# A Mamba scan with its B operand and its product kept in PSUM, and the product with C given wholly to GpSimd

## The diff under test

TensorE spreads B into one PSUM bank, from which VectorE reads it directly; ScalarE copies C only. The product u x B is made by VectorE alone, one 128x452 block at a time, into one of two PSUM banks, and the scan of that block reads it there. The product of block i+1 is issued ahead of the scan of block i. The product with C and the copy of the carry are GpSimd's alone, in two halves of 128x904. There are three buffers of states instead of two. TensorE accumulates a state's products two steps later.

```diff
-        psB, psC = psY, psM
+        psX, psB, psC = psY, psM[0], psM[1]
```

GpSimd:

```diff
-                    mul(dBx[n % 2][:, VB:DB, :], u[:, VB:DB, :], every(Bs[n % 4]), ALU.mult).then_inc(m_db, 1)
...
-                    mul(hC[n % 2][:, VB:DB, :], hS[n % 2][:, VB:DB, :], every(Cs[n % 4]), ALU.mult).then_inc(m_hcp, 1)
+                    for half in range(2):
+                        pool.wait_ge(m_scan, c * (DB * DS) + (n * DB + (half + 1) * HD))
+                        i = slice(half * HD, (half + 1) * HD)
+                        ins = nc.gpsimd.tensor_tensor(hC[n % 2][:, i, :], hS[n % HR][:, i, :], c_of_n, ALU.mult)
+                        if half == 0:
+                            continue
+                        ins.then_inc(m_hc, 1)
+                    nc.gpsimd.tensor_copy(carry[:, n * DB:(n + 1) * DB], hS[n % HR][:, :, MW - 1]).then_inc(m_carry, 1)
```

TensorE:

```diff
+                    pe.wait_ge(m_bu, c * DS + n)
+                    nc.tensor.matmul(psB[:, 0:MW], ident[0:48, DR + n:DR + n + 1].broadcast_to([48, P]),
+                                     dbcc[:, :], start=True, stop=True).then_inc(m_b, 1)
+                    pe.wait_ge(m_cs, c * DS + n)
+                    nc.tensor.matmul(psC[:, 0:MW], ident[0:48, DR + DS + n:DR + DS + n + 1].broadcast_to([48, P]),
+                                     dbcc[:, :], start=True, stop=True).then_inc(m_c, 1)
...
+                spread(0)
+                for n in range(DS):
+                    if n + 1 < DS:
+                        spread(n + 1)
+                    if n >= 2:
+                        accumulate(n - 2)
+                accumulate(DS - 2)
+                accumulate(DS - 1)
```

ScalarE:

```diff
-                    nc.scalar.activation(Bs[n % 4], psB[n % 2][:, 0:MW], ACT.Copy)
-                    nc.scalar.activation(Cs[n % 4], psC[n % 2][:, 0:MW], ACT.Copy).then_inc(m_bcs, 1)
+                    nc.scalar.activation(Cs[n % 4], psC[:, 0:MW], ACT.Copy).then_inc(m_cs, 1)
...
-                    act.wait_ge(m_hc, c * DS + (n + 1))
-                    for d in reversed(range(DB)):
+                    if n >= 2:
+                        act.wait_ge(m_scan, c * (DB * DS) + (n - 1) * DB)
+                    for d in range(DB):
```

VectorE:

```diff
-                    return fire(tt(dBx[n % 2][:, 0:VB, :], u[:, 0:VB, :], wide(Bs[n % 4], VB, MW), ALU.mult))
...
-                    nc.vector.tensor_copy(carry[:, n * DB:(n + 1) * DB], hS[n % 2][:, :, MW - 1])
...
-                    tt(hC[n % 2][:, 0:VB, :], hS[n % 2][:, 0:VB, :], wide(Cs[n % 4], VB, MW), ALU.mult).then_inc(m_hc, 1)
+                def times_b(n, d):
+                    if d == 0:
+                        dve.wait_ge(m_b, c * DS + (n + 1))
+                    if n * DB + d >= 2:
+                        dve.wait_ge(m_scan, c * (DB * DS) + (n * DB + d - 1))
+                    ins = tt(psX[d % 2][:, 0:MW], u[:, d, :], psB[:, 0:MW], ALU.mult)
+                    if d == DB - 1:
+                        ins.then_inc(m_bu, 1)
+                        return None
+                    return fire(ins)
+
+                def scan(n, d, made):
+                    if d == 0:
+                        dve.wait_ge(m_dA, c * DS + (n + 1))
+                        if n >= HR:
+                            dve.wait_ge(m_carry, c * DS + (n + 1 - HR))
+                    if made is None:
+                        dve.wait_ge(m_bu, c * DS + (n + 1))
+                    else:
+                        dve.wait_ge(m_chain, c * M_CHAIN + made)
+                    ins = nc.vector.tensor_tensor_scan(hS[n % HR][:, d, :], dA[n % 2][:, d, :], psX[d % 2][:, 0:MW],
+                                                       carry[:, n * DB + d:n * DB + d + 1], ALU.mult, ALU.add)
+                    ins.then_inc(m_scan, 1)
+
+                steps = [(n, d) for n in range(DS) for d in range(DB)]
+                made = [times_b(0, 0)]
+                for i, (n, d) in enumerate(steps):
+                    if i + 1 < len(steps):
+                        made.append(times_b(*steps[i + 1]))
+                    scan(n, d, made[i])
```

More of the change, by code:

```diff
@@ L26 @@
 TAPS = 4
-VB = 2
+HD = DB // 2
+HR = 3
 MW = 452
@@ L208, in build @@
         hC = [work[:, (2 + i) * q:(3 + i) * q].rearrange("p (d n) -> p d n", d=DB) for i in range(2)]
-        dBx0 = work[:, 4 * q:5 * q].rearrange("p (d n) -> p d n", d=DB)
+        poly = work[:, 4 * q:5 * q].rearrange("p (d n) -> p d n", d=DB)
         hS0 = work[:, 5 * q:6 * q].rearrange("p (d n) -> p d n", d=DB)
         free = wparts[:, :, :, :, :].rearrange("p s w q n -> p (s w q n)").bitcast(F32)
-        dBx = [dBx0, free[:, 0:q].rearrange("p (d n) -> p d n", d=DB)]
-        hS = [hS0, free[:, q:2 * q].rearrange("p (d n) -> p d n", d=DB)]
-        Bs, Cs = [[free[:, 2 * q + (2 * i + j) * MW:2 * q + (2 * i + j + 1) * MW] for i in range(4)] for j in range(2)]
+        hS = [hS0] + [free[:, i * q:(i + 1) * q].rearrange("p (d n) -> p d n", d=DB) for i in range(2)]
+        Cs = [free[:, 2 * q + i * MW:2 * q + (i + 1) * MW] for i in range(4)]
         dbc = row[0:48, 0:MN]
@@ L279, in build @@
         m_dA = sem("m_dA")
[L280 to L283, removed]
+        m_b = sem("m_b")
+        m_bu = sem("m_bu")
+        m_c = sem("m_c")
+        m_cs = sem("m_cs")
+        m_scan = sem("m_scan")
+        m_carry = sem("m_carry")
         m_hc = sem("m_hc")
-        m_hcp = sem("m_hcp")
         m_acc = sem("m_acc")
@@ L379, in _ @@
                 pool.dma_start(dst, a[key]).then_inc(mw_in, DMA)
[L381 to L389, removed]
-            with pool.Fori(0, NC) as c:
[L391 to L395, removed]
-                    mul(dBx[n % 2][:, VB:DB, :], u[:, VB:DB, :], every(Bs[n % 4]), ALU.mult).then_inc(m_db, 1)
-                pool.wait_ge(m_chain, c * M_CHAIN + (len(LOG1P) + 2))
-                times_b(0)
+            pool.sem_inc(m_hc, HR)
+            with pool.Fori(0, NC) as c:
                 for n in range(DS):
-                    if n + 1 < DS:
-                        times_b(n + 1)
-                    pool.wait_ge(m_h, c * DS + (n + 1))
+                    pool.wait_ge(m_cs, c * DS + (n + 1))
                     if n >= 2:
                         pool.wait_ge(m_acc, c * DS + (n - 1))
-                    mul(hC[n % 2][:, VB:DB, :], hS[n % 2][:, VB:DB, :], every(Cs[n % 4]), ALU.mult).then_inc(m_hcp, 1)
+                    c_of_n = Cs[n % 4].rearrange("p (o n) -> p o n", o=1).broadcast_to([P, HD, MW])
+                    for half in range(2):
[6 more added lines that the diff above has]
+                    nc.gpsimd.tensor_copy(carry[:, n * DB:(n + 1) * DB], hS[n % HR][:, :, MW - 1]).then_inc(m_carry, 1)
             pool.wait_ge(y_used, Y_BANKS + Y0["f2"])
@@ L631, in spread, with accumulate @@
                 def spread(n):
[L633 to L646, removed]
+                    pe.wait_ge(m_bu, c * DS + n)
[4 more added lines that the diff above has]
+                                     dbcc[:, :], start=True, stop=True).then_inc(m_c, 1)
+                def accumulate(n):
+                    pe.wait_ge(m_hc, c * DS + (n + 1 + HR))
                     for d in range(DB):
@@ L689, in _ @@
             act.sem_inc(h_used, H_BANKS)
-            act.sem_inc(m_bcs, 2)
             n_own = [0]
@@ L868, in _, with take_c @@
                     nc.scalar.activation(zg[:, d, :], psH[(i + DB + d) % H_BANKS][:, 0:MW], ACT.Silu).then_inc(h_used, 1)
-                def take_bc(n):
-                    act.wait_ge(m_bc, c * DS + (n + 1))
+                def take_c(n):
+                    act.wait_ge(m_c, c * DS + (n + 1))
                     if n >= 4:
-                        act.wait_ge(m_hc, c * DS + (n - 1))
-                        act.wait_ge(m_hcp, c * DS + (n - 1))
-                    nc.scalar.activation(Bs[n % 4], psB[n % 2][:, 0:MW], ACT.Copy)
-                    nc.scalar.activation(Cs[n % 4], psC[n % 2][:, 0:MW], ACT.Copy).then_inc(m_bcs, 1)
-                take_bc(0)
-                take_bc(1)
+                        act.wait_ge(m_hc, c * DS + (n - 3 + HR))
+                    nc.scalar.activation(Cs[n % 4], psC[:, 0:MW], ACT.Copy).then_inc(m_cs, 1)
+                take_c(0)
                 act.wait_ge(m_chain, c * M_CHAIN + (len(LOG1P) + 1))
                 for n in range(DS):
-                    if n + 2 < DS:
-                        take_bc(n + 2)
-                    act.wait_ge(m_hc, c * DS + (n + 1))
-                    for d in reversed(range(DB)):
+                    if n >= 2:
+                        act.wait_ge(m_scan, c * (DB * DS) + (n - 1) * DB)
+                    for d in range(DB):
                         last = nc.scalar.activation(dA[n % 2][:, d, :], delta[:, d, :], ACT.Exp, scale=mA3[:, n, d:d + 1])
                     last.then_inc(m_dA, 1)
+                    if n + 1 < DS:
+                        take_c(n + 1)
             n_own[0] += NC * DB
             act.wait_ge(m_y, NC + 1)
-            act.wait_ge(m_hcp, NC * DS + 2)
+            act.wait_ge(m_hc, NC * DS + HR)
```

(24 more changed lines are left out.)

## The computation

```python
dt  = dbc[..., :DT_RANK]
Bm  = dbc[..., DT_RANK:DT_RANK + D_STATE]
Cm  = dbc[..., DT_RANK + D_STATE:]
delta = jax.nn.softplus(dt @ dt_proj_w.T + dt_proj_b)
A   = -jnp.exp(A_log)
dA  = jnp.exp(jnp.einsum('bld,dn->bldn', delta, A))
dBx = (delta * xs)[..., None] * Bm[:, :, None, :]

def step(h, inp):
    dA_t, dBx_t, C_t = inp
    h = dA_t * h + dBx_t
    y = jnp.einsum('bdn,bn->bd', h, C_t)
    return (h, y)
```

## Where the time went without the edit

| | before |
|---|---|
| median of 3 runs | 2570.36 us |
| span of the profiled execution (its own time is not listed apart from the three) | 2566.1 us |
| PE, DVE, ACT, POOL busy over the span | 85%, 64%, 39%, 13% |
| VectorE busy in the first chunk's steps (1236 to 1403 us) | 158.54 of 167 us |
| GpSimd busy there | 89.81 us |
| granted TensorE clock there | 0.71 |
| wait for the last accumulation (L1362), three times | 11.9 us |
| first wait in a chunk for GpSimd's product with B | 2.04 us in the second chunk |

### Its profile

How to read it: one execution, slowest core, us unless ns; L and a number is a source line. 1 busy time by engine, 2 the same in 40 slices (tenths; PEclk the granted TensorE clock), 3 DMA queues, 4 the chain that set the end, 5 groups by cost and what they waited for, 6 DMA issues and landing times.

```text
span 2566.1 us, 31965 instructions
## 1 busy us (share of the span) xinstructions
PE 2169.3 (85%) x11952; PEld 1454.2 (57%) x11952; DVE 1635.0 (64%) x2144; ACT 1001.5 (39%) x1432; POOL 328.6 (13%) x136
## 2 busy tenths in 40 slices
PE   3989988999999999897575566576789989999998
PEld 2756656676777676673222222222467757676766
DVE  7565577644544445565899799799664665454443
ACT  1045541455544645314332432332231245455453
POOL 5020000000000000000354355255000000000000
PEclk7889999899999999997677677677898989999999
DMA  4001100111111111000000000000310011111110
GB/s 173 17 5 47 45 19 19 35 49 40 36 36 36 36 54 36 19 27 0 0 0 0 0 0 0 0 0 0 136 32 1 1 35 36 47 42 36 36 36 23
DMA packets 26281, 76.42 MB, mean 30 GB/s; under 512 B 6706, under 2 KB 11820, under 8 KB 25644
## 3 DMA queue, kind: packets, MB, share of 16 engines
q1 hardware_dynamic: 24700, 62.79, 7.4%
q0 software_dynamic: 1456, 11.81, 1.2%
HBM read 73.20 MB, written 1.39 MB: 29 GB/s over the span
## 4 chain that ended last, share of the span: by engine, by line
PE 61%; DVE 24%; issue 10%; ACT 3%; DMA 1%; POOL 0%; DVEq 0%; ACTq 0%; POOLq 0%
PE psH L470 24%; PE psY L485 24%; PE psY L522 8%; DVE wparts L1334 5%; DVE work L1334 5%; PE psY L534 2%; DVE work L1324 2%; DVE xn L962 1%; PE psM L452 1%; ACT xn L760 1%; PE psH L618 1%; DVE st L947 1%; ACT work L770 1%; DVE x L1081 1%; DVE work L1299 1%
## 5 line engine op out<-in xcount | busy, mean ns | idle before, releaser
L485 PE MATMUL psY<-wparts,work 128*128 128x256 f16 (+1 forms) x6072 | 685.2, 274 | 32.5 <-DVE x L1081 28.2
L470 PE MATMUL psH<-work,wparts 128*128 128x512 f16 (+1 forms) x3312 | 657.0, 359 | 13.0 <-issue 9.9
L485 PEld LDWEIGHTS psY<-wparts,work 128*128 128x128 f16 (+1 forms) x6072 | 599.8, 100 | 117.7 <-DVE x L1081 38.9
L760 ACT ACTIVATE xn<-psH,b 128x512 f32<-128x512 f32 (+1 forms) x552 | 341.6, 631 | 508.8 <-PE psH L470 502.3
L1063 DVE SCALAR_TENSOR_TENSOR work<-xn,work 128x1024 f16<-128x1024 f32 (+1 forms) x276 | 302.7, 1098 | 350.7 <-ACT work L770 349.8
L470 PEld LDWEIGHTS psH<-work,wparts 128*128 128x128 f16 x3312 | 327.5, 99 | 321.5 <-issue 34.0
L648 PE MATMUL psH<-work,ident 128*128 128x452 f32 x384 | 249.8, 818 | 184.1 <-DVE work L1359 184.1
L1081 DVE SCALAR_TENSOR_TENSOR x<-psY,gates_s,x 128x256 f32<-128x256 f32 (+1 forms) x308 | 147.8, 482 | 276.2 <-PE psY L485 274.0
L648 PEld LDWEIGHTS psH<-work,ident 128*128 128x128 f32 x384 | 106.2, 290 | 324.2 <-issue 324.2
L770 ACT ACTIVATE work<-xn 128x1024 f16<-128x1024 f32 (+1 forms) x276 | 263.8, 956 | 10.3
L1334 DVE TENSOR_TENSOR_SCAN work<-work,carry 128x452 f32<-128x452 f32 x96 | 151.6, 1637 | 12.4 <-POOL work L396 12.4
(11 more groups left out here) (220 smaller groups left out, 1885.7 us busy)
## 6 DMA issues: line engine op xcount, KB each, us to landing
stage<-in_w SPq DMA_DIRECT2D x92, 512.0 KB, 4.4
adjT<-in_adj SPq DMA_DIRECT2D x11, 677.0 KB, 16.7
adjT<-in_adj POOLq DMA_DIRECT2D x1, 7447.0 KB, 21.7
b<-in_b SPq DMA_DIRECT2D x28, 128.0 KB, 3.7
x<-in_x SPq DMA_DIRECT2D x1, 1408.0 KB, 6.6
out<-x SPq DMA_DIRECT2D x1, 1280.0 KB
work<-in_g2k POOLq DMA_DIRECT2D x1, 1024.0 KB, 7.9
adjT<-in_mwin POOLq DMA_DIRECT2D x1, 1024.0 KB, 5.0
```

The lines of the kernel that those rows point to most:

```text
L470: last = nc.tensor.matmul(psH[(h0 + i) % H_BANKS][:, 0:CHUNK_W[c]], wparts[:, s, 0, wq, (k * fb + f) * P:(k * fb + f + 1) * P], x16[xq][:, ...
L485: last = nc.tensor.matmul(psY[(y0 + i) % Y_BANKS][0:rows(t), 0:D], hT[fb][(s * NC + c) % 2][hq][:, f, n * P:n * P + rows(t)], wparts[:, s, ...
L760: nc.scalar.activation(hraw[:, (i0 + i) % 4, 0:CHUNK_W[c]], psH[(h0 + i) % H_BANKS][:, 0:CHUNK_W[c]], func, bias=b1[:, s, f:f + 1], scale= ...
```

## Measured

Change in run time: -2.2%.

| | before | after |
|---|---|---|
| median | 2566.95 us (4 runs, 2562.18 to 2571.79) | 2510.57 us (4 runs, 2508.81 to 2512.97) |
| ratio on record, from the single runs (the two medians divide to 0.978) | | 0.9775, 95% interval 0.9757 to 0.9794 |
| span of the profiled execution | 2566.1 us | 2508.1 us |
| state loop, first projection of chunk 1 (L618 / L608) to the start of the last L1362 / L1355 | 1205.85 to 1812.0 us | 1202.61 to 1762.5 us |
| VectorE's waits in it for dA | none listed | 71.8 us, 45 times |

A forecast was written before the change was run, and what follows sets the result against it. The prediction took VectorE to bound the 48-step state loop: four pairs at 7.2 us plus 0.2 us waits, 7.4 us a step against 9.94, so 122 us off 2570 gives 2448 us, 8 in 10 between 2410 and 2505 us.

The forecast's parts named there:

- VectorE's step falling from 9.94 to 7.4 us: State loop, 48 steps: each step shortens from 9.94 to 7.4 us, 122 us less in all.
- turn-taking: State loop before the change: each of GpSimd's two products costs VectorE about 1.8 us, 3.6 us a step.
- PSUM ending it: State loop: GpSimd's turns no longer stop VectorE when an operand is in PSUM; otherwise 11.0 us a step, 2621 us.
- VectorE's own work: State loop after the change: four pairs of product (0.68 us) and scan (1.12 us), 7.2 us a step.
- 0.2 us more: Each state-loop step: a product waits for the scan before it, and B's single bank for TensorE; 7.4 us in all.
- The ends and starts of the chunks: Three chunks: about 2 us more at each end, some 2 us less waiting at each start; these cancel.

## Afterwards

### Why the prediction was wrong

The forecast was 2448 us, from VectorE's step falling from 9.94 to 7.4 us; measured were 2510.57 us against 2566.95 us before. The direction and the mechanism of the gain were right, the size was not: 56 us in place of 122.

**Main cause of the gain: the scan no longer shares its operands' way with GpSimd.** In the kernel before, a scan that started beside a GpSimd product took 2.92 us, one that started alone 1.12; VectorE's product with B took 2.92 us beside GpSimd and 1.10 alone. The forecast rested on reading this as turn-taking, and on PSUM ending it, and named the second as not shown. It is shown now: after the change 192 scans lie between 1.128 and 1.156 us. With the product with B put back into SBUF alone, scans of up to 3.06 us returned and the kernel took 2582.91 us, 72 us more than with PSUM and slower than the kernel before. So giving GpSimd the whole product with C and VectorE the whole product with B gained nothing without the product's two PSUM banks (measured only with B spread ahead of C, as in the change). The Trainium skill, SBUF — State Buffer, section Who interferes with whom, has the same rule: a VectorE instruction with two SBUF inputs contends with a GpSimd instruction that reads SBUF; one with at most one SBUF input, outside the modes that take two ports, does not. Trace and run agree, 1.15 against up to 3.06 us.

**VectorE's own work was sized well.** A step has four pairs of a product with B and a scan. The forecast took 0.68 us for the product and 1.12 us for the scan, 7.2 us for four pairs. Measured are 0.63 and 1.15 us, and 1.73 us from scan to scan, 6.9 us.

**The step that failed: "0.2 us more" for all waits, and so a step of 7.4 us.** The forecast counted only the wait of a product for the scan before it and for TensorE's bank of B, 9.6 us over 48 steps; VectorE's waits within the steps measured 87.6 us. The wait for dA, which ScalarE makes by four exponentials a state, stood at nothing. The mean step of the second chunk is (1554.57 - 1419.53) / 15 = 9.00 us, 2.1 us above the four pairs. I had looked at VectorE's operations and at TensorE's bank of B, and not followed the new chain round: VectorE's fourth product releases TensorE's spread of B, the spread of C stands behind it in TensorE's queue, ScalarE's copy of C waits for that, ScalarE's four exponentials stand behind the copy, and the first scan of the next state waits for them. No data ties C's spread or the exponentials to that product; the queues do. In the kernel before, B and C were copied two states ahead of the exponentials, and VectorE never waited for dA; the change gave that lead up. Over the kernel this shows as 71.8 us of waiting for dA, 1.5 us a step, and 15.8 us of waiting for B, 0.3 us a step. With the two spreads merely exchanged, so that C goes first, the wait for dA was zero, the step 7.31 us and the kernel 2436.64 us, near what had been forecast for the change (7.4 and 2448 us). With one more copy of C on ScalarE it lost 19 us in the original order and 0.7 us in the exchanged one. That removes TensorE's and GpSimd's own pace, and ScalarE's load, as explanations.

The length of that loop also moves with TensorE's clock. Two steps of the kernel after, told apart by the bracket at the first scan (each step runs from one scan with a bracket to the next):

```profile
1429.45 1.16 DVE L1342 TENSOR_TENSOR_SCAN wparts<-work,carry,psY 128x452 f32<-128x452 f32 x1 [1.97 <-ACT work L878]
1433.05 1.87 PE L624 MATMUL psM<-dbcc,ident 48*128 48x452 f32 x2 [6.55 <-DVE psY L1326]
1434.72 1.71 PE L627 MATMUL psM<-dbcc,ident 48*128 48x452 f32 x2
1439.38 1.16 DVE L1342 TENSOR_TENSOR_SCAN wparts<-work,carry,psY 128x452 f32<-128x452 f32 x1 [1.97 <-ACT work L878]
...
1449.30 1.16 DVE L1342 TENSOR_TENSOR_SCAN work<-work,carry,psY 128x452 f32<-128x452 f32 x1 [1.97 <-ACT work L878]
1452.90 1.02 PE L624 MATMUL psM<-dbcc,ident 48*128 48x452 f32 x2 [0.81 <-DVE psY L1326]
1453.77 0.92 PE L627 MATMUL psM<-dbcc,ident 48*128 48x452 f32 x2
...
1457.63 1.16 DVE L1342 TENSOR_TENSOR_SCAN wparts<-work,carry,psY 128x452 f32<-128x452 f32 x1 [1.22 <-ACT work L878]
```

A step is 9.93 us where the spreads come after a gap of 6.55 us on TensorE and take 1.87 and 1.71 us, and 8.33 us where the gap was 0.81 us and they take 1.02 and 0.92 us: the spreads are 1.64 us shorter together, the step 1.60. The granted clock over the slow pair (1433.0 to 1436.4 us) is 0.50 of the full speed, the level of 1.2 GHz, and over the fast pair (1452.8 to 1454.7) 1.00, 2.4 GHz; over that chunk's steps it is 0.73.

**The ends and starts of the chunks.** For each end 2 us more were forecast; the waits for the last accumulation grew from 11.9 to 25.5 us, 4.5 us each, since after the last scan GpSimd's last two halves, its carry copy and TensorE's accumulations of the last states follow one another. At the starts, 6 us were to be saved; it was 12.4 us, as the first chunk's start alone had waited 8.3 us for GpSimd. Both were sized too low, by 7.6 and 6.4 us; that they still nearly cancel is luck.

**The sum.** From the first scan of a chunk to the end of VectorE's last operation on its states, the three chunks took 469.5 us before (156.5 each) and 421.9 us after (138.7, 140.7 and 142.5): 47.6 us less, where 122 had been forecast. After the change 66.7 us of the shortfall arise, 8.79 us a step in the mean in place of 7.4. Another 7.6 us come from the kernel before, where 9.94 us is the step in the middle of a chunk: the first takes 11.8 us, the last two, for which GpSimd has no further product with B, 8.09 and 7.23, and the mean is 9.78. With the starts (12.4 us) and the ends (-13.6 us) the steps make 46.4 us, beside 46.3 us for the whole loop.

The other 11.7 us of the spans' difference (58.0 us) lie outside the loop and were no part of the forecast: 3.2 us ahead, 8.5 us behind, where the kernel before took 754.1 us from the end of the loop and the one after 745.6. Towards the end of the kernel before two stretches of 50 us have a granted clock of 0.97 and TensorE busy 47.8 us; after the change every such stretch but the last has clock 1.00 and 50.0 us. By that about 4 us can be placed, an estimate; why it differs was not tested, and the rest has no explanation. The single runs of the kernel before differ by 9.6 us among themselves.

### What to carry to other kernels

When VectorE and GpSimd work side by side, look at the single durations of one VectorE instruction with two SBUF inputs: two values, one of them ending a fixed time after GpSimd's, mean that the engines take turns; in this kernel one operand in PSUM ended it. Then, before you count a saved step, go once round the new semaphores through all the in-order queues, from the last operation of a step to the first of the next; whatever stands behind a late-released instruction in a queue is late with it, though its own data have long been there. An instruction that hangs on nothing late (here the spread of C) goes ahead of the one that does.

### What the runs showed of the hardware

- The turns cost GpSimd as much as VectorE: a product of 128x904 takes 2.09 us beside VectorE operations with a PSUM operand and about 2.87 us in the kernel before (2.08 us there too while VectorE is idle, at the start of the loop), and a copy of 128x4 goes from 0.19 to 0.99 us when scans read both streams from SBUF. A long GpSimd span is not all work.
- A scan of 452 columns takes 1.15 us with a stream from PSUM and, with GpSimd idle, 1.12 to 1.15 us with both from SBUF, against 0.63 us for a product of the same size that reads one operand from PSUM and writes there. The PSUM stream costs the scan next to nothing; the scan itself is the dear part.
